# Unused products in TensorE's waits, and three pieces of work moved by one step to five blocks

## The chip, the cores and the metric

The kernel runs on one core of one Trainium2 chip. The metric is the device time of one execution in microseconds: lower is better. Three timed runs of the kernel before took 676.32, 677.5 and 677.67 us, and their median, 677.5 us, is its time here. One further execution was recorded by the hardware profiler, and all rows below are from it.

## The reference

The reference is a two-layer decoder over x (1 x 1024 x 128, fp32) with a context of 6404 rows of 128. Six residual blocks follow one another, each on a LayerNorm of x:

```python
    # local attention, 16 heads, windows of 3 tokens, forward and backward, then a GELU
    x = x + _L0_attn_ref(_layernorm(x, axis=-1), ...)
    # cross attention 1: one head of 128, scores = (x Wq + bq)(ctx Wk + bk)^T, softmax over 6404 keys
    x = x + _L0_xattn_ref(ctx_1024, _layernorm(x, axis=-1), ...)
    # a linear map by FFT with a sparse weight: y = real(ifft(fft(x) @ w)) + bias
    x = x + _L0_ffn_ref(_layernorm(x, axis=-1), ...)
    # causal self attention, 16 heads of 8
    scores = jnp.einsum('bhqk,bhsk->bhqs', q, k) * scale
    scores = jnp.where(causal, scores, -inf)
    x = x + einsum('hdv,bhsv->bsd', o_w, softmax(scores) @ v)
    # cross attention 2: the same context, scores = (x W^T + b)(ctx W^T + b)^T, values are ctx itself
    x = x + _L1_xattn_ref(_layernorm(x, axis=-1), ctx_1024, L1_xattn_W, L1_xattn_b)
    # 8 experts (128 -> 512 -> 128, GELU), the best 2 of each row weighted, plus a shared product, then a norm
    x = x + _L1_ffn_ref(_layernorm(x, axis=-1), ...)
    return x
```

## The kernel before, in words

Each engine has its own instruction stream, written out by hand, and the engines meet at semaphores. What stands first in an engine's stream is done first, so a wait in it holds everything behind it. The program goes through six stages.

The opening (`opening_pe`, L566) does the local attention and prepares matrices. It starts with products whose result nobody reads (`keep_clock`, L561): fp16, 128 x 256, of a tile of ones, 48 of them, and 6 later. Such products keep TensorE occupied and write to a bank of PSUM that is free just then.

A cross attention (`attention`, L846, called for both) works on 4 chunks of 256 queries, and each chunk on 26 blocks of up to 256 keys, 104 blocks in one sequence. At step t TensorE does the scores of block t (`score`, six fp16 products: high and low parts) into one of four PSUM banks, and the products with the values of block t - 38 (`values`), so scores run 38 blocks ahead of values. ScalarE copies scores out of PSUM, VectorE keeps a running maximum RM of them (L1054), later subtracts the row maximum (L1094), ScalarE takes the exponential (L1009), and GpSimd splits the exponentials of some blocks into a high and a low half (L918, L920). The maximum that is subtracted has to be known first for a chunk's 256 queries: at block 3 of the next chunk TensorE turns RJ (`turn_maxima`), at block 4 VectorE reduces it and writes a diagonal matrix DG (L1084), and at block `SPREAD_AT` TensorE multiplies ones with DG (`spread_maxima`, L990), which spreads the maxima over all partitions. `alongside` gives other work a fixed step t.

Between the attentions (`glue_pe`, L1398) rows are normalized, turned, and mixed with the matrix of the FFT block (`mix`). The causal attention (`causal_pe`, L1614) has two passes. The first computes every row block's scores only for their maxima (rows of `ITEMS`, L1637, with a mask of L1635 in diagonal tiles) and ends, per lot (a group of four heads and a half of the queries), with a turn of the maxima (L1624), which GpSimd has split into two fp16 parts MXP (L1755 to L1763). The second computes scores (L1649, in pairs of heads), exponentials (ScalarE, L1709), masks (GpSimd, L1768) and values (L1665). `plan()` (L1563 on) distributes the items of pass 1 over the steps of pass 2 by a quota; at its end stands a rule that a single last item is taken along with the one before it. That single last item is the turn of the last lot.

The queries of the second attention are made in two halves: the first before it starts, the second within it, by `merge_second_half_pe`, `_dve` and `_act` (L1921 to L1965), tables that name a block t for each step of the chain: divide, turn back, project, add, statistics (mean and variance, L1838 to L1845), scale and shift on GpSimd (L1851 to L1856), apply on ScalarE (L1953), turn on TensorE (L1861), query, fold, and the queries' low half QL with the column CB (L1878, L1880). Only block 52 on needs these queries. GpSimd splits expert weights in the same stretch (L2029 to L2035).

Then the experts (`expert_pe`, L2196): the gate (128 x 8, L2199), the shared product (L2205), a turn of the last two row blocks (`expert_turn`, L2128), and 8 experts.

Of the kernel before, what the change touches and what calls it, by code (L numbers as in the profile page):

```python
# [13 lines left out]
P = 128  # L14
# [34 lines left out]
def decoder_kernel(nc, a, out):  # L49


    with ExitStack() as ctx:
# [507 lines left out]

        def keep_clock(pe, bank, count):  # L561

            for _ in range(count):
                pe.matmul(PS[:, bank, 0:2 * P], ONES16[:, 0:P], ONES16[:, :], start=True, stop=True)

        def opening_pe(pe):  # L566
# [11 lines left out]
            local_scores(pe, 1)  # L578
            project(pe, 7)
            local_sums(pe, 0)  # L580
            local_spread(pe, 0)
            project(pe, 8)
# [13 lines left out]
            turn_lots(pe, range(1, 2))  # L596
            early_turn(pe, 3, 0)
            early_fold(pe, 0)

        def opening_act(act):  # L600
# [228 lines left out]
        LAG = 38  # L829
        TURN_AT, DIAGONALS_AT, SPREAD_AT = 3, 4, 6  # L830
        SLOTS = LAG + 3
# [566 lines left out]
        def glue_pe(pe):  # L1398
# [9 lines left out]

            turn(pe, 1, 3)
            project_out(pe, 3)  # L1410
            turn(pe, 2, 0)
            turn(pe, 2, 1)
            mix(0)
            turn(pe, 2, 2)
            mix(1)
            mix(2)
            turn(pe, 3, 0)
            turn(pe, 3, 1)
            pe.wait_ge(s_cw, 6)
            project_rows(pe, 0)  # L1420
# [153 lines left out]
        def plan():  # L1574
# [5 lines left out]
            for n in range(N2):  # L1580
# [12 lines left out]
                if len(ITEMS) - upto == 1:  # L1593
                    upto += 1
                per_step.append(range(done, upto))
# [5 lines left out]
        def pool_order():  # L1601

            at = [-1 if LAST_ROW[lot] < AHEAD else next(n for n in range(N2) if LAST_ROW[lot] in WITH_STEP[n])
                  for lot in range(LOTS)]
            order = ([(n + 0.5, "mask", n) for n in MASKED_STEPS] + [(n, "maxima", lot) for lot, n in enumerate(at)]
                     + [(FINAL + RSTD_STEP, "rstd", 0)])
            return [(what, which) for _, what, which in sorted(order)]
# [313 lines left out]
        def merge_second_half_pe(pe, t):  # L1921
# [5 lines left out]
            if t == 13:  # L1927
                merge_project(pe, 1)
            if t == 19:
                merge_turn_norm(pe, 1)  # L1930
            if t == 22:
                merge_query(pe, 1)
            if t == 25:
                merge_fold(pe, 1)

        def merge_second_half_dve(dve, t):
            if t in (2, 6):
                merge_divide(dve, HT + (t - 2) // 2)
                merge_divide(dve, HT + (t - 2) // 2 + 1)
            if t == 13:  # L1940
                merge_add(dve, 1)
                merge_statistics(dve, 1)
            if t == 26:
                merge_query_rest(dve, 1)

        def merge_second_half_act(act, t):
            if t == 10:
                act.wait_ge(s_ct2, 2)
                act.activation(ANT[:, half_of(1)], PS[:, BACK_BANK[1], :], ACT.Copy).then_inc(s_ca2, 1)
            if t == 16:  # L1950
                act.wait_ge(s_gnm, len(APPLY_ORDER) + 1)
                for m in half_tiles(1):
                    done = act.activation(XN[:, m, :], X[:, m, :], ACT.Identity, bias=NM[:, m:m + 1], scale=RS[:, m:m + 1])  # L1953
                done.then_inc(s_ga, 1)
            if t == 19:
                act.wait_ge(s_gt, len(TURN_ORDER) + 2)
                act.activation(XT[:, half_of(1)], PS[:, NORM_BANK[1], :], ACT.Copy).then_inc(s_gk, 1)
            if t == 22:
                act.wait_ge(s_q, 2)
                act.activation(QF2[:, half_of(1)], PS[:, QUERY_BANK[1], :], ACT.Identity,  # L1960
                               bias=C["L1_xattn_b"][:, 0:1]).then_inc(s_qs, 1)
            if t == 25:
                act.wait_ge(s_qf, EARLY_QUERIES + 2)
# [232 lines left out]
        def expert_pe(pe):  # L2196
# [66 lines left out]
            pe.wait_ge(s_fin, QCHUNKS + 3)  # L2263
            gate(range(0, 3 * QT))
            shared(range(HT, 3 * QT))
            expert_turn(pe, 3)
            pe.wait_ge(s_gk, TURNS_BEFORE + QUARTERS)
# [367 lines left out]
```

## Time and profile before

| | us |
|---|---|
| median of three timed runs | 677.5 |
| the profiled execution, its own time | 674.0 |
| its span, first to last instruction | 672.0 |
| TensorE busy in the span | 621.8 |
| VectorE busy | 557.8 |
| ScalarE busy | 460.5 |
| GpSimd busy | 311.1 |

The mean granted clock of TensorE over the span is 0.986 of the full 2.4 GHz. PE is TensorE's matmul stream and PEld its weight loads, DVE is VectorE, ACT is ScalarE, POOL is GpSimd. In a timeline one row joins instructions of one line that follow one another: where it starts, how long it lasts, the engine and line, output and inputs, the count, and in brackets how long the engine stood idle before it and what released it. The busy time says how full an engine is over the whole; what a change of order is worth can only be read where an engine stands.

### The profile page before, as it was taken

The numbers are of one execution on the slowest core, as the hardware profiler recorded it, in microseconds if no ns is written. First come the engines' busy times: TensorE is split into PE (matmuls) and PEld (weight loads), VectorE is DVE, ScalarE is ACT, GpSimd is POOL, SyncE is SP. The second block draws the span as 40 slices with busy tenths as digits, with TensorE's granted clock in tenths as the row PEclk, the third lists the DMA queues.
The fourth block names the chain that finished last, engine by engine and source line by source line (L and its number), as shares of the span: only waits on it lengthen the run. The fifth ranks groups of instructions, "written<-read, shape, count | busy, mean of one in ns | idle before, by whom it ended". The sixth has DMA issues, their size and how long they took to land. (4 is left out here: it accounts for less than half of the span.)

```text
span 672.0 us, 14777 instructions
## 1 busy us (share of the span) xinstructions
PE 621.8 (93%) x5711; PEld 468.6 (70%) x5711; DVE 557.8 (83%) x1166; ACT 460.5 (69%) x774; POOL 311.1 (46%) x414
## 2 busy tenths in 40 slices
PE   8898899999998878899999998899999999999993
PEld 6777689999988754333332366799999888777773
DVE  5778789999998758998887358999999993888887
ACT  3565788887877464456667657796878897866661
POOL 1576338575566740322210138197888876010001
PEclk9889999999999989999999999999999999899998
DMA  8200000000008001000000021201010000000001
GB/s 265 86 1 1 1 2 1 1 2 1 2 2 251 2 12 45 10 1 1 1 1 0 1 64 33 63 8 28 31 32 3 1 1 2 1 1 2 1 2 31
DMA packets 11100, 16.82 MB, mean 25 GB/s; under 512 B 1548, under 2 KB 8856, under 8 KB 10776
## 3 DMA queue, kind: packets, MB, share of 16 engines
q1 hardware_dynamic: 10888, 15.89, 7.8%
q8 instruction: 45, 0.74, 0.5%
q14 instruction: 23, 0.19, 0.1%
q10 hardware_dynamic: 144, 0.01, 0.0%
HBM read 10.13 MB, written 0.52 MB: 16 GB/s over the span
## 5 line engine op out<-in xcount | busy, mean ns | idle before, releaser
L1009 ACT ACTIVATE BIG<-BIG,PBIAS 128x512 f32<-128x512 f32 x208 | 143.5, 710 | 37.5 <-DVE BIG L1094 37.1
L1054 DVE TENSOR_TENSOR RM<-PS,RM 128x512 f32<-128x512 f32 x192 | 128.0, 676 | 20.8 <-ACT BIG L1029 17.6
L1029 ACT ACTIVATE BIG<-PS 128x512 f32<-128x512 f32 x208 | 120.0, 581 | 29.9 <-PE PS L944 25.6
L1094 DVE TENSOR_TENSOR BIG<-BIG,PS 128x512 f32<-128x512 f32 x200 | 131.6, 677 | 0.0
L920 POOL TENSOR_TENSOR BIG<-BIG 128x512 f16<-128x512 f32 x96 | 111.6, 1164 | 11.1 <-ACT BIG L1014 4.0
L942 PE MATMUL PS<-QH,CT 128*128 128x256 f16 (+1 forms) x408 | 111.9, 274 | 4.5 <-DVE RM L1051 2.2
L944 PE MATMUL PS<-QH,CT 128*128 128x256 f16 (+1 forms) x408 | 111.9, 274 | 0.0
L943 PE MATMUL PS<-QL,CT 128*128 128x256 f16 (+1 forms) x408 | 111.8, 274 | 0.0
L972 PE MATMUL PS<-VN,BIG 128*128 128x129 f32 x832 | 111.7, 277 | 0.0
L1709 ACT ACTIVATE BIG<-PS 128x1024 f32<-128x1024 f32 (+3 forms) x96 | 73.7, 811 | 48.0 <-PE PS L1649 47.8
L972 PEld LDWEIGHTS PS<-VN,BIG 128*128 128x128 f32 x832 | 101.2, 192 | 1.0
L1744 DVE TENSOR_REDUCE MXC<-PS 128x4 f32<-128x512 f32 x144 | 90.3, 685 | 12.5 <-PE PS L1637 12.2
L918 POOL CAST BIG<-BIG 128x512 f16<-128x512 f32 x88 | 54.7, 622 | 72.3 <-ACT BIG L1009 68.6
L960 PE MATMUL PS<-VN,BIG 128*128 128x129 f16 x384 | 70.4, 219 | 8.2 <-POOL BIG L920 8.1
L962 PE MATMUL PS<-VN,BIG 128*128 128x128 f16 x384 | 70.5, 221 | 0.0
L964 PE MATMUL PS<-VN,BIG 128*128 128x129 f16 x384 | 70.2, 218 | 0.0
L2296 ACT ACTIVATE BIG<-PS,AMT 128x512 f32<-128x512 f32 x64 | 42.6, 700 | 27.8 <-PE PS L2226 27.8
L1637 PE MATMUL PS<-BIG 128*128 128x512 f16 x144 | 48.4, 381 | 0.6 <-DVE MXC L1744 0.4
L942 PEld LDWEIGHTS PS<-QH,CT 128*128 128x128 f16 (+1 forms) x408 | 40.1, 98 | 11.5 <-DVE RM L1051 2.5
L1649 PE MATMUL PS<-BIG 128*128 128x512 f16 (+3 forms) x192 | 45.6, 328 | 0.5 <-DVE BIG L1735 0.2
L960 PEld LDWEIGHTS PS<-VN,BIG 128*128 128x128 f16 x384 | 36.9, 96 | 13.2 <-issue 11.8
L943 PEld LDWEIGHTS PS<-QL,CT 128*128 128x128 f16 (+1 forms) x408 | 39.9, 98 | 5.2 <-issue 0.7
(384 smaller groups left out, 1262.4 us busy)
## 6 DMA issues: line engine op xcount, KB each, us to landing
BIG<-BIG SPq DMA_DIRECT2D x2, 2048.0 KB, 8.6
VN<-in_ctx SPq DMA_DIRECT2D x1, 1664.0 KB
VN<-in_ctx SPq DMA_DIRECT2D x1, 1536.0 KB, 9.7
BIG<-in_L_ffn_W SPq DMA_DIRECT2D x6, 256.0 KB, 3.1
XN<-in_L_ffn_W SPq DMA_DIRECT2D x6, 256.0 KB, 2.8
BIG<-BIG SPq DMA_DIRECT2D x32, 32.0 KB, 1.8
XT<-in_L_ffn_W SPq DMA_DIRECT2D x4, 256.0 KB, 3.6
SQUARES<-in_squares SPq DMA_DIRECT2D x1, 960.0 KB, 6.0
```

Source lines behind the costliest of these rows:

```text
L920: pool.tensor_tensor(low, slot(b), high, ALU.subtract).then_inc(s_pl, 1)
L942: pe.matmul(o, CTH[:, keys], QH[:, qs], start=True, stop=False)
L943: pe.matmul(o, CTH[:, keys], QL[:, qs], start=False, stop=False)
L944: mm = pe.matmul(o, CTL[:, keys], QH[:, qs], start=False, stop=True)
L960: pe.matmul(o, high[:, own], v[:, 0, 0:P + 1], start=False, stop=False, skip_group_check=True)
L972: mm = pe.matmul(PS[:, OUT_BANK[c % 2], t * QW:t * QW + P + 1], slot(b)[:, k * QW + t * P:k * QW + (t + 1) * P], v, start=(j == 0 and k == ...
L1009: act.activation(slot(b), slot(b), ACT.Exp, bias=PBIAS[0:rows_of(chunk(b)[1]), :]).then_inc(s_pr, 1)
L1029: act.activation(slot(b), score_bank(b), ACT.Copy).then_inc(s_scc, 1)
L1054: dve.tensor_tensor(r, score_bank(b), r, ALU.max).then_inc(s_ring, 1)
L1094: dve.tensor_tensor(s2, s2, m.unsqueeze(1).broadcast_to([P, 2, QW]), ALU.subtract).then_inc(s_sub, 1)
L1709: act.activation(PB[:, n % PBS, 2 * pair:2 * pair + 2, 0:width], PS[:, 2 * pair:2 * pair + 2, 0:width], ACT.Exp, scale=float(HD) ** -0.5). ...
L1744: dve.tensor_reduce(MXC[:, maxima_home(lot), t % HT, :, k], PS[:, BANK[j], :].rearrange("p (i q) -> p i q", q=P), AX.X, ALU.max).then_inc( ...
```

## The change

It has five parts. (1) `keep_clock` takes a column offset, and 60 unused products are put into ten places: 5 and 9 around the first sums of the local attention, 4 and 6 around `early_fold` at the end of the opening, 4, 10, 5, 9 and 4 between the attentions, and 4 at the gate. (2) `SPREAD_AT` goes from 6 to 7 for all chunks of both attentions. (3) `plan()` holds the last turn of the causal maxima back by rule until the last step but one, and `pool_order()` is adapted so that GpSimd's order stays as it was. (4) In the second half's tables, statistics go from block 13 to 15, apply from 16 to 18, the turn from 19 to 21, the query from 22 to 24, the fold from 25 to 27 (its copy to 28), and the queries' low half from 26 to 31. (5) At the gate the turn of the last row blocks goes ahead of two shared products.

```diff
-        def keep_clock(pe, bank, count):
+        def keep_clock(pe, bank, count, at=0):
             for _ in range(count):
-                pe.matmul(PS[:, bank, 0:2 * P], ONES16[:, 0:P], ONES16[:, :], start=True, stop=True)
+                pe.matmul(PS[:, bank, at:at + 2 * P], ONES16[:, 0:P], ONES16[:, :], start=True, stop=True)
...
             project(pe, 7)
+            keep_clock(pe, 0, 5)
             local_sums(pe, 0)
+            keep_clock(pe, 0, 9)
             local_spread(pe, 0)
...
             early_turn(pe, 3, 0)
+            keep_clock(pe, 5, 4)
             early_fold(pe, 0)
+            keep_clock(pe, 5, 6)
...
-        TURN_AT, DIAGONALS_AT, SPREAD_AT = 3, 4, 6
+        TURN_AT, DIAGONALS_AT, SPREAD_AT = 3, 4, 7
...
             turn(pe, 1, 3)
+            keep_clock(pe, 7, 4)
             project_out(pe, 3)
             turn(pe, 2, 0)
+            keep_clock(pe, 7, 10)
             turn(pe, 2, 1)
             mix(0)
             turn(pe, 2, 2)
             mix(1)
             mix(2)
+            keep_clock(pe, 7, 5)
             turn(pe, 3, 0)
+            keep_clock(pe, 7, 9)
             turn(pe, 3, 1)
+            keep_clock(pe, 7, 4)
...
                 if len(ITEMS) - upto == 1:
-                    upto += 1
+                    upto += 1 if n == FINAL - 1 else 0
+                upto = min(upto, len(ITEMS) - 1) if n < FINAL - 1 else upto
...
-            at = [-1 if LAST_ROW[lot] < AHEAD else next(n for n in range(N2) if LAST_ROW[lot] in WITH_STEP[n])
+            at = [-1 if LAST_ROW[lot] < AHEAD else next(n for n in range(N2) if LAST_ROW[lot] - (lot == LOTS - 1) in WITH_STEP[n])
...
-            if t == 19:
+            if t == 21:
                 merge_turn_norm(pe, 1)
...
             if t == 13:
                 merge_add(dve, 1)
+            if t == 15:
                 merge_statistics(dve, 1)
-            if t == 26:
+            if t == 31:
                 merge_query_rest(dve, 1)
...
-            if t == 16:
+            if t == 18:
                 act.wait_ge(s_gnm, len(APPLY_ORDER) + 1)
...
             gate(range(0, 3 * QT))
+            expert_turn(pe, 3)
             shared(range(HT, 3 * QT))
-            expert_turn(pe, 3)
+            keep_clock(pe, GATE_BANK, 4, 2 * P)
             pe.wait_ge(s_gk, TURNS_BEFORE + QUARTERS)
```

Three places show what the change does to the order on an engine. Lines in the changed kernel are numbered 4 to 11 higher than before. The first is TensorE at the end of the causal attention. L1649 (after: L1659) are the scores of pass 2, L1637 and L1635 (L1647, L1645) the rows of pass 1, L1624 (L1634) the turn of the maxima, L1665 (L1675) the values, and L1806 (L1816) the first product of the merge. Before:

```order
L1649 MATMUL PS<-BIG 128x384 x2
L1637 MATMUL PS<-BIG 128x512
L1649 MATMUL PS<-BIG 128x384 x2
L1635 MATMUL PS<-BF_ALL 128x512
L1637 MATMUL PS<-BIG 128x512
L1624 MATMUL PS<-IDH,MXP 128x128 x4
L1665 MATMUL PS<-BIG 32x512 x4
L1649 MATMUL PS<-BIG 128x256 x4
L1665 MATMUL PS<-BIG 32x512 x4
L1649 MATMUL PS<-BIG 128x128 x4
L1665 MATMUL PS<-BIG 32x384 x4
L1806 MATMUL PS<-SQUARES 128x128 x2
```
After:

```order
L1659 MATMUL PS<-BIG 128x384 x2
L1647 MATMUL PS<-BIG 128x512
L1659 MATMUL PS<-BIG 128x384 x2
L1645 MATMUL PS<-BF_ALL 128x512
L1647 MATMUL PS<-BIG 128x512
L1675 MATMUL PS<-BIG 32x512 x4
L1659 MATMUL PS<-BIG 128x256 x4
L1675 MATMUL PS<-BIG 32x512 x4
L1659 MATMUL PS<-BIG 128x128 x4
L1634 MATMUL PS<-IDH,MXP 128x128 x4
L1675 MATMUL PS<-BIG 32x384 x4
L1816 MATMUL PS<-SQUARES 128x128 x2
```
The turn now stands behind the scores 128 wide; before, it stood ahead of the last two groups of scores and all three groups of values, and now only the last values follow it.

The second place is VectorE at the start of the second attention. L1054 (L1058) is the running maximum of a block, L1833 (L1843) the addition of the second half, L1838 to L1845 (L1848 to L1855) its statistics, L1878 and L1880 (L1888, L1890) the low half of its queries. Before:

```order
L1054 TENSOR_TENSOR RM<-PS,RM 128x512 x7
L1833 TENSOR_TENSOR X<-PS,X 128x512
L1838 BN_STATS ST<-X 128x6 x4
L1842 BN_AGGR MV<-ST 128x2 x4
L1845 TENSOR_SCALAR VE<-MV 128x4
L1054 TENSOR_TENSOR RM<-PS,RM 128x512 x12
L1054 TENSOR_TENSOR RM<-PS,RM 4x256
L1059 TENSOR_TENSOR RM<-RM 128x512
L1063 TENSOR_TENSOR RJ<-RM 128x256
L1878 TENSOR_TENSOR QL<-PS,QH 128x512
L1880 COPY CB<-PS 128x4
```
After, in two pieces of the same stretch, with the join and the first blocks of the next chunk between them:

```order
L1058 TENSOR_TENSOR RM<-PS,RM 128x512 x7
L1843 TENSOR_TENSOR X<-PS,X 128x512
L1058 TENSOR_TENSOR RM<-PS,RM 128x512 x2
L1848 BN_STATS ST<-X 128x6 x4
L1852 BN_AGGR MV<-ST 128x2 x4
L1855 TENSOR_SCALAR VE<-MV 128x4
L1058 TENSOR_TENSOR RM<-PS,RM 128x512 x10
```

```order
L1088 TENSOR_SCALAR DG<-SQUARES,MX 128x128 x2
L1058 TENSOR_TENSOR RM<-PS,RM 128x512
L1888 TENSOR_TENSOR QL<-PS,QH 128x512
L1890 COPY CB<-PS 128x4
L1058 TENSOR_TENSOR RM<-PS,RM 128x512 x3
```
Two maxima now stand between the addition and the statistics, and the low half of the queries follows the row maxima of the first chunk and its diagonals (L1088), not the join (L1063) as before.

The third place is TensorE between the attentions. L1236 (L1240) turns rows, L1248 and L1249 (L1252, L1253) project, L1405 and L1406 (L1409, L1410) mix, and L564 are the unused products. Before:

```order
L1236 MATMUL PS<-SQUARES,OT 128x128 x2
L1248 MATMUL PS<-SQUARES,XT 128x128
L1249 MATMUL PS<-XN,SQUARES 128x128
L1248 MATMUL PS<-SQUARES,XT 128x128
L1249 MATMUL PS<-XN,SQUARES 128x128
L1236 MATMUL PS<-SQUARES,XN 128x128 x4
L1405 MATMUL PS<-MIX,XT 128x128
```
After:

```order
L1240 MATMUL PS<-SQUARES,OT 128x128 x2
L564 MATMUL PS<-ONES 128x256 x4
L1252 MATMUL PS<-SQUARES,XT 128x128
L1253 MATMUL PS<-XN,SQUARES 128x128
L1252 MATMUL PS<-SQUARES,XT 128x128
L1253 MATMUL PS<-XN,SQUARES 128x128
L1240 MATMUL PS<-SQUARES,XN 128x128 x2
L564 MATMUL PS<-ONES 128x256 x10
L1240 MATMUL PS<-SQUARES,XN 128x128 x2
L1409 MATMUL PS<-MIX,XT 128x128
```
Four unused products stand between the turn of the last rows of the attention and their projection, and ten between two turns that followed one another.

## Rows read from the trace of the kernel before

**Rows 1.** Page, section 1: busy time, share of the span and instructions
```profile
PE 621.8 (93%) x5711; PEld 468.6 (70%) x5711; DVE 557.8 (83%) x1166; ACT 460.5 (69%) x774; POOL 311.1 (46%) x414
```

**Rows 2.** Windows: stretch, us, busy PE, PEld, DVE, ACT, POOL, PEclk, DMA, GB/s
```profile
24.60:28.00 3.40, 3.40 (x15) 2.88 (x14) 2.83 (x3) 2.48 (x5) 1.12 (x1) 0.50 0.03 7
45.00:48.40 3.40, 3.40 (x23) 2.66 (x21) 1.77 (x3) 2.23 (x5) 3.40 (x4) 0.51 0.01 2
236.00:239.50 3.50, 3.48 (x17) 3.50 (x18) 1.34 (x8) 0.77 (x2) 1.31 (x3) 0.53 0.00 0
574.10:577.50 3.40, 3.40 (x13) 2.04 (x13) 3.37 (x8) 1.93 (x3) 0.00 (x0) 0.51 0.00 0
440.00:540.00 100.00, 97.67 (x1052) 90.60 (x1050) 96.12 (x174) 81.47 (x138) 85.36 (x99) 1.00 0.06 17
```

**Rows 3.** Timeline of all engines, the last causal steps
```profile
367.26 1.51 ACT L1709 ACTIVATE BIG<-PS 128x768 f32<-128x768 f32 x2 [0.57 <-PE PS L1649]
...
370.50 0.64 POOL L1768 TENSOR_SCALAR_AFFINE_SELECT BIG<-BIG 128x512 f32<-128x512 f32 x1
...
370.75 0.38 PE L1624 MATMUL PS<-IDH,MXP 128*128 128x128 f16 x4 [2.56 <-POOL MXP L1763]
...
371.07 1.07 PE L1665 MATMUL PS<-BIG 128*32 128x512 f32 x8
371.18 0.69 DVE L1735 TENSOR_TENSOR BIG<-PS,BIG 128x512 f16<-128x512 f32 x1 [1.93 <-PE PS L1624]
...
373.93 0.85 PE L1665 MATMUL PS<-BIG 128*32 128x384 f32 x8
...
374.72 0.44 PE L1806 MATMUL PS<-SQUARES 128*128 128x128 f32 x2
```

**Rows 4.** Timeline, the second half's statistics and what follows
```profile
385.50 0.17 DVE L1845 TENSOR_SCALAR VE<-MV 128x4 f32<-128x4 f32 x1
...
410.28 1.15 POOL L2035 TENSOR_TENSOR BIG<-BIG 128x512 f16<-128x512 f32 x1
410.56 0.89 DVE L1845 TENSOR_SCALAR VE<-MV 128x4 f32<-128x4 f32 x1
411.37 2.47 DVE L1054 TENSOR_TENSOR RM<-PS,RM 128x512 f32<-128x512 f32 x4
...
412.11 0.28 PE L942 MATMUL PS<-QH,CT 128*128 128x256 f16 x1 [1.66 <-DVE RM L1054]
...
413.17 1.65 ACT L1953 ACTIVATE XN<-X,NM,RS 128x128 f32<-128x128 f32 x4 [2.09 <-POOL NM L1856]
...
415.33 1.29 DVE L1054 TENSOR_TENSOR RM<-PS,RM 128x512 f32<-128x512 f32 x2 [1.49 <-ACT BIG L1029]
```

**Rows 5.** Waits of TensorE, whole span: us in total, times, longest
```profile
PE PS L990 <- DVE DG L1084: 2.6, 4, 0.9
```

**Rows 6.** Timeline of TensorE, waits and the narrow products behind them
```profile
10.77 0.82 PE L564 MATMUL PS<-ONES 128*128 128x256 f16 x6
...
23.59 0.92 PE L401 MATMUL PS<-SQUARES,BIG 114*128 114x114 f32 x6 [1.10 <-ACT BIG L395]
...
236.02 0.49 PE L1236 MATMUL PS<-SQUARES,XN 128*128 128x128 f32 x2 [1.28 <-ACT XT L1241]
...
573.83 0.77 PE L2199 MATMUL PS<-AMT,BIG 128*128 128x8 f32 x4 [0.47 <-ACT BIG L2133]
```

**Rows 7.** Waits of TensorE from 374 to 396, the only one
```profile
PE PS L1649 <- ACT BIG L1709: 0.2, 1, 0.2
```

**Rows 8.** Timeline, around spreads of both attentions
```profile
86.87 1.64 ACT L277 ACTIVATE XN<-X,NM,RS 128x128 f32<-128x128 f32 x4
...
89.20 0.69 DVE L1054 TENSOR_TENSOR RM<-PS,RM 128x512 f32<-128x512 f32 x1 [0.94 <-ACT BIG L1029]
...
467.05 0.69 DVE L1054 TENSOR_TENSOR RM<-PS,RM 128x512 f32<-128x512 f32 x1 [0.36 <-ACT BIG L1029]
```

**Rows 9.** Waits of VectorE from 24 to 37
```profile
DVE BIG L367 <- PE PS L360: 0.8, 1, 0.8
```

## What was predicted before the changed kernel ran

> **What bounds the kernel now.** I read the page first, then windows of the granted clock, then the waits of TensorE, and then the timelines of all engines around each edited place. The page has TensorE busy in 93% of the span [rows 1], and in the middle of the second attention VectorE is busy for 96.12 of 100 us beside TensorE's 97.67 [rows 2]: there either one can set the pace. So time can be won only where TensorE or VectorE stands still or runs slowly. The reader should see four kinds of that.
> First, a hole of 2.56 us in the causal attention, where TensorE waits for maxima that the GpSimd engine splits [rows 3]. Second, a stumble early in the second attention, where the statistics of the second half block VectorE, and TensorE (1.66 us), ScalarE (2.09) and VectorE (1.49) stand in turn [rows 4]. Third, the product that spreads the row maxima, which waits for VectorE four times, 2.6 us in all [rows 5]. Fourth, stretches of some 3.4 us in which the granted clock is 0.50 to 0.53, so the 1.2 GHz level: at 24.6, 45.0, 236.0 and 574.1 us [rows 2]. Each comes after TensorE has stood still and done narrow products for a few us [rows 6].
>
> **The last causal maxima.** Now the order is: scores 384 wide, rows, turn, values, scores 256 wide, values, scores 128 wide, values, merge. The turn stands on maxima parts that are written at about 370.6 (the mask that follows them on GpSimd starts at 370.50), and it starts at 370.75 [rows 3]. After it come, from 371.07 to 373.93, values, scores, values and scores again, 2.86 us [rows 3], none of which needs it. The change puts exactly these ahead of it. They can start at 370.75 - 2.56 = 368.19 and end at about 371.05; the scores in them need the exponentials begun at 367.26, 1.51 long, so done at 368.77, when one group of values (1.0) has just kept TensorE till 369.2. The turn then starts at 371.05, its maxima ready since 370.75. The last values need the mask of 370.50 (0.64 long), ready as they start; they end 0.32 + 0.79 after the turn's start (370.75 to 371.07, and 373.93 to 374.72), at 372.2, and VectorE's addition (0.69, beginning 0.43 after the turn starts) is done then too. The merge starts at about 372.2 and not at 374.72: 2.5 gained. Behind it, from 374 to 396, TensorE waits 0.2 us in all [rows 7], so what is gained there stays. I take **-2.4**; between -1.2 (a mask or an exponential late by half of it) and -2.6.
>
> **The second half's front.** Statistics come two blocks later, and so do ScalarE's apply and TensorE's turn. Before, the chain was: variance ready at 411.45 (410.56 and 0.89), GpSimd free at 411.43 (410.28 and 1.15), ScalarE's apply from 413.17. VectorE had only four maxima (2.47) to do behind the statistics and stood 1.49 before 415.33 [rows 4]. Two more maxima now come ahead of them. They cost nothing: TensorE does not run dry after score 16, its 1.66 shrinks to about 1.0. GpSimd would not have begun before 411.43 anyway, as it works through expert weights until then. So the chain starts only some 0.3 later, with two blocks more done (two times 0.62 on VectorE): about 0.95 won. The fold and the low part of the queries, moved from 26 to 31, add no work and take 0.8 us out of the stretch that the spread waits for. I take **-1.1**, between 0 (TensorE's own 0.65 a block is what binds until block 34) and -1.7. The expert weights are loaded after the queries' low part, so some 3 us later; GpSimd first needs them several blocks on.
> The variance is a small VectorE operation of 128x4, and took 0.89 us with GpSimd's subtraction running beside it, and 0.17 at 385.50 [rows 4]. The Trainium skill (SBUF — State Buffer, Terms) says that VectorE and GpSimd share a port pair, held for a whole instruction, so that the loser fully blocks. By the trace the statistics meet GpSimd or not depending on where they land; by that rule the move could save or cost another 0.7, and I count neither.
>
> **The spread of the maxima**, eight times one block later. Where it waits (four times, 0.65 on average) the block of scores before it now goes first. But in the second attention VectorE is as full as TensorE, and what it then lacks in the records is idle time of 0.36 before 467.05 [rows 8]: only that is won, and once more in the next chunk. In the first attention VectorE stood 0.94 before 89.20, but ScalarE had an apply of 1.64 from 86.87 on [rows 8] and would have kept it waiting anyway; I count 0.4 there. In the last chunk of each attention the shift of the next values now waits for a product that comes one group of values (1.0) later, which costs 0 to 0.75 where VectorE has little slack. Sum 0.36 + 0.36 + 0.4 - 0.2: **-0.9**, between +0.5 and -2.6.
>
> **Products whose result is unused.** 60 are added, 128x256 in fp16. Such a product is one every 0.11 us (six of them in 0.82, less the last one's own 0.28, so five steps in 0.54) [rows 4, 6], so 60 cost 6.6 us of TensorE, all put ahead of waits: nine in a wait of 1.10 (0.99), ten in one of 1.28 (1.10), and the others are as few as their waits allow [rows 6]. As long as the clock is full they are hidden. What they are to bring is that the clock does not fall. Had it been full:
> - from 24.6, 3.4 us at half clock hold 1.7 us of lost time. VectorE's wait of 0.8 for TensorE's scores behind it [rows 9] says that at least half of it shows; I take 1.3, between the two: **-1.3**.
> - from 45.0, the same 1.7, but beside copies on VectorE and ScalarE that TensorE waits for: **-0.6**.
> - from 236.0, the first mix, whose products lie in the first half of that stretch, comes some 0.85 earlier (half of 1.7), and VectorE, GpSimd, ScalarE and TensorE follow one another behind it: **-0.7**.
> - at 574.1 the next products then wait for VectorE, which is busy 3.37 of 3.4 us [rows 2]. What is won is only the turn ahead of two shared products, which fill the wait of 0.47 [rows 6]: **-0.3**.
> Bounds of these four: 0 if nothing holds the clock; -5.1 at most, three times 1.7 (the fourth stretch is VectorE's).
> Against this speaks the Trainium skill (TensorE: Matmul & The Clock Gate, What's actually happening): the moment of the transition is variable from run to run of the same kernel. By that, filled waits shift where the clock falls without forbidding it, and these terms come to nothing. This case's runs show something of the kind: the profiled execution took 674.0 us, the three timed ones 676.32 to 677.67.
>
> **The sum.** -2.4 - 1.1 - 0.9 - 1.3 - 0.6 - 0.7 - 0.3 = -7.3. The span goes from 672.0 to 664.7, the profiled execution's own time from 674.0 to 666.7. The median of the timed runs, 677.5, lies 3.5 above it, and I carry that difference along: 670.2 us.
>
> **Rivals.**
> A. The clock does not care: it falls in as many stretches as before, or elsewhere. For it: the waits filled are 0.5 to 1.3 us each, and narrow products remain between them. Against it: the stretches follow exactly these places. What remains is -2.4 - 1.1 - 0.9 - 0.3 = -4.7: 672.8 us.
> B. The reordered waits come back. The exponential or the mask holds TensorE where the turn did (-1.2 and not -2.4), and VectorE, at 96 of 100 us, takes the place of every wait that goes in the second attention (nothing from front and spread); the clock terms come in at half, -1.4. Sum -2.9: 674.6 us. For it: VectorE's load [rows 2]. Against it: the hole of 2.56 lies in a place where VectorE and ScalarE are idle.
> C. Slower. The unused products run at half clock and overrun their waits. At 0.21 each, nine take 1.92 in a wait of 1.10 and ten take 2.13 in one of 1.28, so 19 overrun by 1.67 and 60 by about 5.3; real products behind them at half clock for two more stretches lose 3.4. With -4.7 from the rest that is +4.0: 681.5 us. It decides from the point where overrun and loss together exceed 4.7, which takes almost all groups. For it: two of them come right where the clock was at half. Against it: they are dense themselves, and the granted clock was 1.00 when each of these waits began.
> D. No change, 677.5: the timed runs, 3.5 us above the profiled one, already stand behind other waits than the ones I read, and the edits meet none of theirs. Nothing in the profile speaks for it but that difference.
>
> **Chances.** Forecast 0.50, A 0.26, B 0.13, C 0.04, D 0.07. A measurement of this kernel can tell about 0.2% (1.4 us) from no change. Forecast, A and nearly all of B are faster by more: 0.88; same 0.07; slower 0.05. The range of 8 in 10 reaches from 666.5 (all clock terms at their bound of 1.7, so 2.5 more than counted, and 1 more from the rest) to 675.0, which takes in A and the middle of B.
>
> **What would show it.** The turn of the last maxima without a wait before it, and the merge's first product some 4.9 us after the start of the 768-wide exponentials (367.26) and not 7.5; if a wait of over 1 us for ScalarE or GpSimd stands there, that step is wrong. No wait over 0.3 us before the spread in the second attention, and TensorE's 1.66 before score 17 gone or under 1.1. Granted clock near 1.00 in the opening and between the attentions; the mean over the span rises from 0.986 to about 0.99 or more. If the clock has as many half stretches as before, A holds. If unused products start 0.21 apart and waited-for work is late behind them, C. The forecast is wrong on the whole if the median lies above 675 or the hole of 2.56 us is still there.

## The result: 8.8 us faster, and where they went

The changed kernel's median is 668.12 us (667.45 to 668.60, four runs) against 676.91 for the kernel before: 8.8 us less, a ratio of 0.9866, 95% interval 0.9839 to 0.9893. Run again beside the experiments it was 668.33 against 676.90, 8.6 us less (0.9879, 0.9855 to 0.9904). The prediction was 670.2, with 666.5 to 675.0 as its range.

The page of the changed kernel opens like this (span; busy time by engine; the granted clock in 40 slices, in tenths of full speed):

```profile
span 665.9 us, 14897 instructions
...
PE 623.1 (94%) x5771; PEld 468.7 (70%) x5771; DVE 557.0 (84%) x1166; ACT 459.2 (69%) x774; POOL 311.6 (47%) x414
...
PEclk9999999999999999999999999999999999999997
```

Against [rows 1] no engine's busy time moved by more than 1.3 us. TensorE has 60 more products, 6.6 us at 0.11 each, but is busy only 1.3 us longer, as the slow stretches are gone. What went is idle time and slow time. The clock row has no slice below 9 but the last, which lies behind the last product. The windows that answer [rows 2], at the same places of the program (stretch, us, busy PE, PEld, DVE, ACT, POOL, PEclk, DMA share, GB/s):

```profile
24.60:28.00 3.40, 3.27 (x24) 2.51 (x22) 2.68 (x5) 2.41 (x6) 0.38 (x1) 1.00 0.01 2
45.00:48.40 3.40, 2.90 (x36) 2.49 (x34) 1.89 (x3) 3.15 (x7) 3.40 (x4) 1.00 0.01 2
234.70:238.20 3.50, 3.45 (x31) 3.45 (x32) 2.21 (x12) 0.77 (x2) 2.23 (x4) 1.00 0.00 0
568.00:571.40 3.40, 3.40 (x21) 1.87 (x19) 3.36 (x8) 1.93 (x3) 0.00 (x0) 1.00 0.00 0
434.00:534.00 100.00, 97.47 (x1048) 90.03 (x1047) 95.88 (x174) 80.55 (x139) 85.50 (x98) 1.00 0.06 17
```

All four stretches are at full clock. The last causal steps, which answer [rows 3], in the timeline of the changed kernel (start, us, engine, line and operation, in brackets the idle time before):

```profile
365.04 1.51 ACT L1719 ACTIVATE BIG<-PS 128x768 f32<-128x768 f32 x2 [0.57 <-PE PS L1659]
...
366.90 0.61 PE L1659 MATMUL PS<-BIG 128*128 128x256 f16 x4
...
368.14 0.26 POOL L1773 CAST MXP<-MXN 128x16 f16<-128x16 f32 x1
...
368.68 0.39 PE L1634 MATMUL PS<-IDH,MXP 128*128 128x128 f16 x4
...
369.10 0.69 DVE L1745 TENSOR_TENSOR BIG<-PS,BIG 128x512 f16<-128x512 f32 x1 [2.08 <-PE PS L1634]
...
369.85 0.44 PE L1816 MATMUL PS<-SQUARES 128*128 128x128 f32 x2
```

The turn (L1634) has no bracket: its maxima, done at 368.40 (368.14 and 0.26), are there before TensorE is, and VectorE's addition is done (369.10 and 0.69, so 369.79) when the merge starts at 369.85. The merge starts 4.81 us after the exponentials, and 7.46 before; 4.9 was predicted. And the second half's statistics, which answer [rows 4]:

```profile
406.29 1.15 POOL L2046 TENSOR_TENSOR BIG<-BIG 128x512 f16<-128x512 f32 x1
406.44 0.38 DVE L1852 BATCH_NORM_AGGREGATE MV<-ST 128x2 f32<-128x6 f32 x4
406.86 0.61 DVE L1855 TENSOR_SCALAR VE<-MV 128x4 f32<-128x4 f32 x1
407.38 2.47 DVE L1058 TENSOR_TENSOR RM<-PS,RM 128x512 f32<-128x512 f32 x4
407.56 0.23 POOL L1861 TENSOR_SCALAR NM<-MV 128x4 f32<-128x4 f32 x1
...
408.12 0.28 PE L946 MATMUL PS<-QH,CT 128*128 128x256 f16 x1 [1.23 <-DVE RM L1058]
...
409.19 1.65 ACT L1964 ACTIVATE XN<-X,NM,RS 128x128 f32<-128x128 f32 x4 [1.67 <-POOL NM L1866]
...
411.35 1.29 DVE L1058 TENSOR_TENSOR RM<-PS,RM 128x512 f32<-128x512 f32 x2 [1.50 <-ACT BIG L1033]
```

VectorE still stands 1.50 us before 411.35, as before; but two more blocks are done by then. TensorE's wait in this stretch went from 1.66 us to 1.23, and was forecast gone or under 1.1.

To see where each microsecond went, the two traces were laid on one another: for each instruction of VectorE, ScalarE and GpSimd, its start after minus its start before. (The merge on TensorE gives 369.85 - 374.72 = -4.87.) This difference moves in steps:

| place (us in the kernel before) | difference behind it | step |
|---|---|---|
| start to 8, the 48 first products | +1.34 | +1.34 |
| 24 to 31 | -0.02 | -1.36 |
| 45 to 50 | -1.01 | -0.99 |
| first attention, chunks 1 to 3 | -1.55 | -0.54 |
| first attention, last chunk | -1.27 | +0.28 |
| 236 to 243 | -2.25 | -0.98 |
| last causal steps | -4.87 | -2.62 |
| second half's front, with the first spread | -5.73 | -0.86 |
| rest of the second attention | -5.68 | +0.05 |
| gate | -6.07 | -0.39 |

### The profile page after: what moved, and what is told of

It is laid out like the page before. It is cut to its first block and busy times, and to the rows that moved or that the text cites. A ratio compares the mean times of both kernels' runs of the same rounds, so it can differ in the third digit from the quotient of the medians.

```text
span 665.9 us, 14897 instructions
## 1 busy us (share of the span) xinstructions
PE 623.1 (94%) x5771; PEld 468.7 (70%) x5771; DVE 557.0 (84%) x1166; ACT 459.2 (69%) x774; POOL 311.6 (47%) x414
## 5 line engine op out<-in xcount | busy, mean ns | idle before, releaser
L1058 DVE TENSOR_TENSOR RM<-PS,RM 128x512 f32<-128x512 f32 x192 | 128.0, 676 | 19.9 <-ACT BIG L1033 16.5
L1647 PE MATMUL PS<-BIG 128*128 128x512 f16 x144 | 48.4, 380 | 0.6 <-DVE MXC L1754 0.4
L946 PEld LDWEIGHTS PS<-QH,CT 128*128 128x128 f16 (+1 forms) x408 | 39.9, 98 | 11.3 <-DVE RM L1058 3.4
L1659 PE MATMUL PS<-BIG 128*128 128x512 f16 (+3 forms) x192 | 45.6, 328 | 0.5 <-DVE BIG L1745 0.2
L948 PEld LDWEIGHTS PS<-QH,CT 128*128 128x128 f16 (+1 forms) x408 | 39.8, 97 | 4.8
```

Of the source, the lines that this page charges most:

```text
L946: pe.matmul(o, CTH[:, keys], QH[:, qs], start=True, stop=False)
L948: mm = pe.matmul(o, CTL[:, keys], QH[:, qs], start=False, stop=True)
L1058: dve.tensor_tensor(r, score_bank(b), r, ALU.max).then_inc(s_ring, 1)
```

## Experiments

Every kernel was run beside the kernel before, in four groups of runs. The median of the kernel before in them was 676.77, 676.90, 677.46 and 676.09.

**The kernel before, again.** 

> The kernel before, unchanged, timed like a changed one, so that each of its executions comes with its span and granted clock. Two questions. (1) How much of the scatter of the kernel before (674.99 to 677.67) is in the granted clock: if the half-clock stretches vary from execution to execution, spans and clocks differ together, with clock means between about 0.980 and 0.988 and spans from 672 to 676. (2) The 48 products at the start took 6.69 us in the profile of before and 8.03 in that of after, in which nothing differs up to there. If that is chance of an execution, this profile shows one of the two or something between, and the first turn (L284) starts at 8.0 to 9.3; if the change causes it (it can't, by the order of the program), it is 6.7 each time. Ratio to before expected: 1.000, within 0.2%.

676.83 us, ratio 1.0001 (0.9979 to 1.0023); twelve executions from 675.01 to 679.25, granted clocks 0.983 to 0.988. Time and clock go together in part: of all 44 executions of this group the eight with a mean clock of 0.988 took 674.4 to 675.3 us, and the eleven with 0.984 took 677.7 to 679.7. Its profiled execution took 679.17, 5.2 us more than the 674.0 on which all rows of before rest. It is the same program, so every step between the two traces is chance: +1.45 at the first products, +1.2 by 36, -1.0 at 45 to 50, +1.2 at 85 to 96, +0.6 at 243 to 250, +1.5 behind the last causal maxima. All but the first go with stretches at half clock that are in one trace and not in the other; in its windows:

```profile
24.00:30.80 6.80, 5.75 (x22) 5.01 (x23) 4.57 (x8) 4.07 (x7) 1.12 (x1) 0.51 0.01 4
45.00:48.40 3.40, 2.77 (x27) 2.56 (x28) 1.33 (x5) 2.22 (x5) 2.94 (x5) 1.00 0.00 0
85.00:88.40 3.40, 2.53 (x12) 1.80 (x13) 3.03 (x9) 0.78 (x2) 1.44 (x3) 0.59 0.03 7
246.50:249.90 3.40, 3.40 (x7) 1.37 (x7) 0.75 (x1) 0.97 (x2) 1.78 (x4) 0.57 0.00 0
375.50:378.90 3.40, 3.40 (x24) 0.96 (x20) 0.00 (x0) 1.22 (x3) 0.64 (x1) 0.53 0.00 0
```

The stretch at 45 us is not there, one at 85 us is, which no row of the first trace had, and the hole of 2.56 us has one behind it. The stretches keep their size, 3.4 us or twice that, and change their places.

**The unused products alone.** 

> The kernel before with the 60 unused products alone, at their ten places. Theory (they hold the clock): no half-clock stretch in the opening nor between the attentions, 1.36 us won by 31 us, 0.99 more by 50, 1.0 more by 243, and in the timed runs more than in the profile, as the executions before lose more to the clock than the profiled one did: 3.3 us in the profile, some 5 us in the median. Rival A (the clock falls elsewhere): profile and median within 1 us of before. Rival C (they overrun): slower by 1 us or more.

```diff
+            keep_clock(pe, 0, 5)
             local_sums(pe, 0)
+            keep_clock(pe, 0, 9)
...   (all ten places; nothing moved)
```

675.15 us, 0.9973 (0.9954 to 0.9993): 1.6 us, less than the 5 expected. Its profiled execution (673.57) has no stretch at all before the last product, and its steps are those of the changed kernel: -1.35 by 36 us, -0.99 at 50, -0.96 at 243. But only three of twelve executions have a mean clock of 0.993 or more; nine have 0.988 to 0.991. (The four products at the gate stand ahead of the turn in this kernel, whose order is otherwise that of before, and cost 4 x 0.11: a step of +0.44 there, which the changed kernel has not.) One stretch of 3.4 us at half clock is 0.0025 of the mean (1.7 of 672), so one to three are left in those. None of them was profiled, and so where they lie is open; the hole of 2.56 us, which this kernel still has, had one behind it in the run above. The profile also shows a delay that no clock explains, 1.57 us at about 399:

```profile
398.96 1.04 POOL L2038 TENSOR_TENSOR BIG<-BIG,FACTORS 128x512 f32<-128x512 f32 x1 [7.31 <-DMA BIG<-in_L_ffn_W]
...
412.26 1.65 ACT L1962 ACTIVATE XN<-X,NM,RS 128x128 f32<-128x128 f32 x4 [3.53 <-POOL NM L1865]
```

GpSimd waits for the expert weights, whose transfer was issued at 393.76: 5.20 us to here, and 3.63 in the trace before. The second half's scale and shift stand behind four rounds of splitting these weights in GpSimd's order, so ScalarE gets them as much later (its wait is 3.53 against 2.09), and the first chunk ends 1.44 later.

**The last turn alone.** 

> The kernel before with the last turn of the causal maxima alone moved behind the last scores. Theory: the wait of 2.56 us goes, the merge starts 2.6 us earlier against the steps before, and nothing gives it back: -2.6 us in span and median. Rival (given back in the merge or the second attention): the merge is 2.6 earlier and the end less than 1.5. Clock stretches stay at about 24.6, 45 and 236 us.

673.64 us, 0.9948 (0.9927 to 0.9969): 3.1 us. In the timeline the step at the last causal steps is -2.65. 0.2 of it is given back at the end of the second half's front, where the first expert weights came 0.17 us later than in the trace before. That the median gains a little more fits the stretch that the hole sometimes has behind it, but lies within the interval.

**The front alone.** 

> The kernel before with the second half's statistics, apply, turn, query, fold and low half alone moved; the spread stays at block 6. Theory: the chain starts 0.9 us later but with two blocks more done, and -0.4 to -0.9 us is left at the end of the first chunk; so -0.6 us in the span between 400 and 440. Rival (VectorE fills it: the gain of 0.86 in the changed kernel is that of the spread alone): 0. Over the whole run 0 to -1, at the edge of what can be told; the timeline decides, not the median.

675.65 us, 0.9981 (0.9961 to 1.0000): 1.1 us, at the edge of what the runs can tell. The step between 400 and 440 is -0.96, with weights 0.26 later than in the trace before.

**The spread alone.** 

> The kernel before with SPREAD_AT = 7 alone. Theory: 0.35 us at the first chunk of the first attention, 0.2 more at the second and third, 0.26 back at its end, next to nothing in the second attention but at its first chunk (0.4): -0.6 to -0.9 in the aligned timeline. If the moves were simply to add up to the changed kernel's 8.65 with turn (3.1), unused (1.6) and front (1.1), it would have to be -2.8: that tells an interaction from a sum.

676.01 us, 0.9982 (0.9966 to 0.9998): 0.9 us. In the timeline: -0.2 in the first attention's second and third chunk, +0.28 in its last, -0.63 at the second attention's first chunk, 0.0 in its other three. The first chunk of the first attention can't be read, as a half-clock stretch lies at 85 us.

**The changed kernel again, and without its unused products.** 

> The changed kernel, unchanged, beside the kernel before on this chip and beside the three below, with more executions than the first result had (4). Expected 668.3 us, 8.4 below before. Mean granted clocks of its executions 0.993 to 0.997 (no half-clock stretch but the one after the last product) if the changed kernel is free of them always; some at 0.990 if they are only rarer. Its 48 first products between 6.7 and 8.1 us again.

> The changed kernel without its 60 unused products (all moves stay). Theory (the products hold the clock, and in the kernel before alone they leave stretches behind the hole of 2.56 us and at the gate, so alone they gave 1.6 us and together with the moves they give more): clock stretches return at about 24, 45 and 236 us, mean clock 0.985 to 0.989, and the median is 3 to 4 us above the changed kernel, 671.5 to 672.5. Rival (they are worth no more here than alone): 670 us, 1.6 above.

The changed kernel: 668.33 us (668.18 to 668.88), mean clocks 0.992 to 0.997. Without the 60 products: 672.17 (670.01 to 673.94), clocks 0.984 to 0.986, a ratio to before of 0.9931 (0.9904 to 0.9958). The two ranges do not touch: in this company the products are worth 3.8 us. The windows without them:

```profile
25.00:31.80 6.80, 6.65 (x24) 5.68 (x25) 4.30 (x9) 4.54 (x9) 1.33 (x2) 0.54 0.02 4
...
86.00:89.40 3.40, 3.36 (x17) 2.42 (x18) 2.91 (x8) 1.12 (x2) 0.91 (x2) 0.53 0.03 7
239.20:242.60 3.40, 3.36 (x17) 3.39 (x18) 1.22 (x7) 0.77 (x2) 1.19 (x3) 0.53 0.02 5
```

Against the changed kernel that is 2.6 us by 36, 1.5 more by 96 and 1.0 more by 243; between the two profiles it is 5.1 at the end, more than the 3.8 between the medians. At 86 us neither kernel has an unused product near. Whether those in the opening keep this later stretch away is not shown: the kernel before has it in one of its two profiles and not in the other. At the gate both kernels gain 0.39 against before: it is the turn ahead of the shared products, and the 4 products there bring nothing that shows.

**28 products at the start and not 48.** 

> The changed kernel with 28 instead of 48 unused products at its very start. In the six profiles so far these 48 took 6.69 to 8.14 us, with the first turn (L284) ready to go when its input XN is there at 7.7 us (6.59 + 1.11), and started at 7.98 to 9.43, because it stands behind them. Theory: with 28 the turn starts at 7.8 in every execution, 0.2 to 1.6 us are won, 0.9 on average, and the scatter of the changed kernel shrinks. Rival: TensorE then idles ahead of the turn, its clock has not risen by then, and the narrow products of the opening run slowly for longer: 0 or slower.

```diff
-        WARM = 48
+        WARM = 28
-            keep_clock(pe, 0, WARM // 8)
+            keep_clock(pe, 0, 6)
```

667.18 us (665.86 to 668.45), 0.9857 (0.9830 to 0.9883), 1.15 below the changed kernel run beside it, whose interval overlaps with this one. In the timeline it is 1.66 in front of the changed kernel's first profile at 12 us, 1.46 in front of the one run beside it, and keeps this up to 400 us. The start of the changed kernel (first profile) and of this one:

```profile
1.45 8.03 PE L564 MATMUL PS<-ONES 128*128 128x256 f16 x48 [1.45 <-POOL VTAIL L683]
9.32 0.60 PE L284 MATMUL PS<-SQUARES,XN 128*128 128x128 f32 x4
```

```profile
1.45 5.32 PE L564 MATMUL PS<-ONES 128*128 128x256 f16 x28 [1.45 <-POOL VTAIL L683]
7.06 1.00 PE L284 MATMUL PS<-SQUARES,XN 128*128 128x128 f32 x4 [0.28 <-DVE XN L266]
```

The first turn now waits for its input; with 48 it waits for products that nobody reads. Two things of the expectation missed: the turn starts at 7.06 and not at 7.8, and the scatter did not shrink.

**GpSimd's scale and shift ahead of the last round of weights.** 

> The changed kernel, with GpSimd's scale and shift of the second half (L1861 on in the changed kernel) put ahead of the last of its four rounds of splitting expert weights, and not behind it. In ten profiles the time from issuing the first expert weights to GpSimd's first work on them was 3.6 to 5.2 us, and what it was over 3.6 came back as a delay of the same size at the end of the second half's front. Theory (GpSimd's place in line, and so the arrival of the weights, gates the chain): ScalarE's wait of 1.2 to 2.1 us for the shift falls to what VectorE's statistics leave (they are done at 407.5, scale and shift take 1.4: apply from 408.9 and not 409.2 to 409.4), and the delay from late weights goes: 0.3 to 1.0 us against the changed kernel, 0.6 in the median. Rival (VectorE's statistics and its maxima bind): 0.

```diff
             for e in range(FIRST_EXPERTS):
-                split_expert(pool, e)
-                if e == 1:
-                    merge_rstd(pool, 1)
+                for w in range(2):
+                    if (e, w) == (1, 1):
+                        merge_rstd(pool, 1)
+                    for k in range(3):
+                        split_piece(pool, e, w, k)
```

667.48 us, 0.9864 (0.9836 to 0.9893), 0.85 below the changed kernel of the group before. The five executions lie between 667.39 and 667.59, where the changed kernel has 667.45 to 668.88 in ten. In its timeline GpSimd is now the one that waits:

```profile
404.14 1.16 POOL L2046 TENSOR_TENSOR BIG<-BIG 128x512 f16<-128x512 f32 x1
407.09 0.23 POOL L1861 TENSOR_SCALAR NM<-MV 128x4 f32<-128x4 f32 x1 [1.79 <-DVE VE L1855]
...
408.71 1.65 ACT L1964 ACTIVATE XN<-X,NM,RS 128x128 f32<-128x128 f32 x4 [1.22 <-POOL NM L1866]
```

The weights came 5.29 us after their issue, later than in any of the ten profiles before it, and it costs nothing: the step of the second half's front and the first spread is -1.34, as in the kernels whose weights came early.

**The other turns later too.** 

> The changed kernel with the other turns of the causal maxima two rows later as well (TURN_AFTER = 6): the waits of TensorE of 1.04 and 1.07 us for GpSimd's parts at 274 and 283 us would go, as that of 2.56 went. Theory: a wait is worth something only where VectorE is idle. VectorE is busy without a hole from 262 to 292 us, so these two are worth nothing: within 0.3 us of the changed kernel. Rival (a wait of TensorE is a wait, at 93% busy): -2.1 us.

667.47 us (666.57 to 668.09), 0.9862 (0.9833 to 0.9892). The waits of 1.04 and 1.07 us are gone, and the first lies in the changed kernel as the upper, in this one as the lower row:

```profile
274.42 0.38 PE L1634 MATMUL PS<-IDH,MXP 128*128 128x128 f16 x4 [1.04 <-POOL MXP L1773]
```

```profile
274.70 0.39 PE L1634 MATMUL PS<-IDH,MXP 128*128 128x128 f16 x4
```

All waits of TensorE for GpSimd's parts fall from 4.0 us to 1.4. Before them, at 264 us, this kernel is 0.10 in front of the changed one, and behind the causal attention 0.54. Between 284 and 300 us no one number holds, as the rows stand in another order: VectorE's maxima are 0.6 to 1.4 earlier and ScalarE's exponentials 0.4 to 0.8 later. So waits of 2.6 us brought 0.4, much less than the 2.1 of the rival and a little more than the 0.3 that the theory allowed. The reason given for it was not right as it stands: VectorE has a hole of 1.00 us at 280, and is busy for 28.43 of the 30 us from 262. The median is 0.7 to 0.9 below the changed kernel's two, in another group of runs, and the intervals overlap. This profile has a half-clock stretch at 82.6 us, although all 60 products are there:

```profile
82.60:86.00 3.40, 3.40 (x19) 2.50 (x18) 2.92 (x9) 1.97 (x4) 0.26 (x2) 0.54 0.01 2
```

**The better parts together.** 

> The changed kernel with 28 unused products at the start and GpSimd's scale and shift ahead of the last round of weights: 1.15 from the first by the last comparison, 0.3 to 1.0 from the second: 666.6 us, 1.7 below the changed kernel. Rival (the two meet, or the clock falls somewhere else once the start has moved): 667.5 or more.

666.91 us (665.77 to 667.35), 0.9855 (0.9825 to 0.9884).

> The changed kernel with 28 unused products at the start, GpSimd's scale and shift ahead of the last round of weights, and all turns of the causal maxima two rows later (TURN_AFTER = 6). From the runs before: 1.4 below the changed kernel by the first two together (666.91), and 0.4 more by 360 us in the profile of the third, where lots of 512 columns end. If the parts add: 666.5 us. Rival (the turns are worth nothing, the 0.4 was chance): 666.9. Whether a half-clock stretch is left in the opening is read too: one stood at 82 us in the profile of the kernel with TURN_AFTER = 6, although the 60 products were there.

666.34 us (666.24 to 667.16, four runs), 0.9858 (0.9840 to 0.9876). It has the lowest median of all, 2.0 us below the changed kernel by medians of different groups. But the intervals of this and the four kernels above (0.9855 to 0.9864) overlap with one another and with the changed kernel's, so what they add is read from the timelines and not shown by the medians. Its profiled execution has one half-clock stretch, at 23.7 us.

## Why the prediction held, and where it did not

**Last maxima.** Predicted -2.4, measured -2.62 and -2.65 in the timelines. The mechanism was right in each link: the exponentials that the moved scores need come in time, and VectorE's addition is done when the values end. The forecast of 2.4 took a little off a working that gave 2.5.

**Second half's front.** -1.1 predicted, -0.96 alone, or -1.2 without the late weights of that profile. The prediction said that GpSimd would be at the expert weights until 411.43, but took this time as fixed, 0.02 us before VectorE's variance. It is the gate, and it moves: late weights delay the end of the first chunk by nearly as much. ScalarE's apply came 0.4 to 0.5 us later in the program than before where the weights were early (the front alone, 28 products), near the 0.3 forecast, and 0.9 later in the changed kernel. With statistics at block 13, weights 1.57 later than in the first trace made a step of +1.44 (the unused products alone). With the front and the spread moved, lateness of 0.18, 0.24, 0.88 and 1.28 went with steps of -1.31, -1.32, -0.86 and -0.46 (28 products, no products, the changed kernel, and the same again).

**Port pair.** The Trainium skill (SBUF — State Buffer, Terms) says that VectorE and GpSimd lock one another out at a shared port pair, for a whole instruction. The variance of 128x4 took 0.61 us at 406.86 and ended at 407.47, just behind GpSimd's subtraction (406.29 and 1.15, so 407.44); in [rows 4] it took 0.89 and ended at 411.45, 0.02 behind. In the changed kernel run again it took 1.02, and 0.17 where it started 0.01 us ahead of the subtraction (the other turns later too) or after its end. For this instruction the rule holds in these traces. It does not hold up all of VectorE's work: the four aggregates of 128x2 at 406.44, beside the same subtraction, took 0.38 together, and as much in the kernel with the scale and shift moved, where GpSimd stands idle. What the variance loses comes back whole in TensorE's wait for the maxima: 1.23 us with 0.61, 1.63 with 1.02, and 0.80 with 0.17. That is why this wait did not fall under 1.1. It does not move the end of the chunk by itself, as VectorE then waits 1.50 us for ScalarE either way.

**Spread.** This step failed in size. -0.9 was forecast; the changed kernel has -0.54 and +0.28 in the first attention, about -0.4 of its front's step in the second, and nothing in the three other chunks. What it gained there came from the first chunk, where VectorE stood idle beside the spread's wait, which the sum did not count as the spread's. The row before, gone in the kernel with the spread alone:

```profile
429.14 1.35 DVE L1054 TENSOR_TENSOR RM<-PS,RM 128x512 f32<-128x512 f32 x2 [0.88 <-ACT BIG L1029]
```

In the second chunk the prediction gave 0.36 for VectorE's idle time before 467.05 in [rows 8], and as much again in the third. It is still there, 0.35 long, at 461.33 of the changed kernel:

```profile
461.33 0.69 DVE L1058 TENSOR_TENSOR RM<-PS,RM 128x512 f32<-128x512 f32 x1 [0.35 <-ACT BIG L1033]
```

TensorE's waits for the diagonals of 0.65 and 0.31 us there are gone, but TensorE is not busier for it (97.47 of 100 us, and 97.67 before): the time went to waits elsewhere. VectorE, at 95.88 of 100 us, is the likely reason; no run singles it out.

**Unused products.** Forecast -1.3, -0.6 and -0.7; between the two profiled executions -1.36, -0.99 and -0.98. The last two were sized too low: of the 1.7 us that such a stretch loses, more shows in the end than the prediction took. The products run 0.11 apart and fit their waits, so rival C fell:

```profile
20.99 0.71 PE L564 MATMUL PS<-ONES 128*128 128x256 f16 x5
21.89 1.94 PE L383 MATMUL PS<-SQUARES,BIG 128*114 128x16 f32 x18 [0.18 <-ACT BIG L342]
23.68 1.14 PE L564 MATMUL PS<-ONES 128*128 128x256 f16 x9
```

Rival A fell too: ten executions of the changed kernel have clocks of 0.992 to 0.997, the twelve of the kernel before in its repeat 0.983 to 0.988. But the terms were worked out for the four stretches of one execution, and these are not fixed places: the medians say 3.8 us where the terms are 2.6. Of the Trainium skill's sentence that the transition is variable from run to run (TensorE: Matmul & The Clock Gate, What's actually happening) the traces show as much: the places vary between executions of one kernel. The prediction had feared that filled waits would then bring nothing. They make the stretches rarer all the same.

**Gate.** -0.3 forecast, -0.39 measured, and by the turn alone. The stretch at 574 costs nothing, as forecast: the kernel before run again has none there, and no step either.

**Rivals B and D.** The reordered waits came back where B said VectorE would fill them, in the second attention's later chunks. (B's sum does not come out of its terms: -1.2 and -1.4 are -2.6, so 674.9 us, and -2.9 counts the gate's 0.3 twice in part.) A change of 8.6 us is no chance: the repeat of the kernel before gave 1.0001.

**The sum, and the step that failed.** Between the profiled executions the prediction was -7.3, and they are 6.1 apart (674.0 and 667.9). Then it carried along the 3.5 us between the profiled execution of before and the median of its timed runs. That was the wrong step. After the change this distance is 0.2 us. The kernel before scatters over 5 us. The profiles show three things in it that no one trace can tell: how long the 48 first products take, where and how often the clock falls later, and when the weights arrive. Its profiled execution was lucky in the first (6.69 us, the least of eleven profiles with 48 products, which reach 8.24) and the third, and the change takes away most of the second. So the sum was 1.2 us too large between the two traces and the distance 3.3 too large behind them, and 670.2 stands 2.1 above 668.12 because these two errors cancel in part. Without the chance of the first products, 1.34, the steps of the table add up to -7.4. That this is so near -7.3 is in part luck too: the three clock terms gave 3.3 where 2.6 stood, and front and spread together 1.1 where 2.0 stood.

**What stays open.** The parts alone gave 3.1, 1.6, 1.1 and 0.9, 6.8 together, and the whole 8.6. Some 0.8 of the missing 1.8 is the gate: the kernel with the products alone loses 0.44 there, and no kernel with one part has the moved turn that brings 0.39. The rest may lie where the unused products are worth 1.6 alone and 3.8 in company; the clocks (0.988 to 0.991 mostly, against 0.992 to 0.997) speak for stretches that only the moves take away, the hole of 2.56 us above all. But each of these medians has an interval of some 1.4 us on either side, and no execution with such a stretch of that kernel was profiled.

## What to carry to other kernels

Before a wait of the busiest engine is priced, look at what the next busiest does in it: 2.56 us of waiting gave 2.6 where VectorE was idle too, for 1.93 of it, and 2.6 us of waits gave 0.4 where VectorE was 95% busy. One profiled execution is one draw: run the unchanged kernel again, lay the traces on one another, and carry no difference between profile and median along until it is known what it is made of. Work that stands in an engine's queue behind a transfer takes over the transfer's chance; a step that others wait for belongs ahead of it, even where its place costs nothing in the profile at hand.

## What the runs showed of the hardware

The 48 independent products at the start, the same in all kernels but those with 28, took 6.69 to 8.24 us in eleven profiles. In every profile they first start 0.213 us apart and then, from one product to the next, 0.109 apart: the two levels of the clock. In the kernel before the first 13 came at the slow spacing, in the changed kernel 26, and 13 more at 0.104 more each are the 1.34 us of the table's first line. The window from 6 to 7 us, before (12 products) and after (7):

```profile
6.00:7.00 1.00, 1.00 (x12) 0.88 (x10) 0.27 (x2) 0.00 (x0) 0.69 (x1) 1.00 1.00 326
```

```profile
6.00:7.00 1.00, 1.00 (x7) 0.74 (x6) 0.41 (x2) 0.00 (x0) 0.56 (x1) 1.00 0.92 310
```

The granted clock reads 1.00 in both rows, but in the second this is no measurement for the first 0.85 us. The trace's records of the clock begin at 4.11 us in the kernel before and at 6.85 in the changed one, and ahead of the first record a window shows 1.00. The fast spacing begins right behind the record, at 4.27 and 7.03. Over all fourteen profiles the first record lies between 4.11 and 7.30 us, and the spacing changes 0.11 to 0.19 us later. So the slow start stands in no window and in no mean of the granted clock; it has to be read from the spacing of equal products.

The first transfer of expert weights took 3.63 to 5.32 us from its issue to GpSimd's first work, in kernels that issue it alike.
